# Low parts of an adjacency block in one VectorE operation, and another order of the work around the last block's landing

## What was changed

Each block's low part is made by one operation of 8 tiles in place of one of 5 and one of 3 tiles, and it stands behind the scale of the next block; the maximum of the block after that stands behind it. The maximum of the first layer's weights (slot 8) becomes a batch of its own, ahead of the last block's, where it shared one with it. The last block's high and low parts are each made in two operations (tiles 0 to 3 and 4 to 6) with the zeroed diagonal tile between them. On TensorE, `second_product(1)` moves ahead of the last block's Gram matrix, `first_products(4)` behind the total, `second_product(5)` behind the sum of `f_ps`, and the low-part matmuls of the first two products behind `second_product(7)`.

```diff
-BATCHES = ((0,), (1,), (2,), (3,), (4,), (5,), (6,), (7, 8))
+BATCHES = ((0,), (1,), (2,), (3,), (4,), (5,), (6,), (8,), (7,))
...
             def zero_lo(r):
-                pool.wait_ge(at_lo_head, r + 1)
+                pool.wait_ge(at_lo, r + 1)
...
                 if r == M - 1:
-                    nc.scalar.activation(ATh[:, r, 0:r, :], A32[:, r, 0:r, :], ACT.Copy, scale=scale[:, slot(r):slot(r) + 1])
+                    nc.scalar.activation(ATh[:, r, 0:Q, :], A32[:, r, 0:Q, :], ACT.Copy,
+                                         scale=scale[:, slot(r):slot(r) + 1]).then_inc(at_hi_part, 1)
                     act.wait_ge(zeroed, 1)
                     nc.scalar.activation(AZh[:, r, :], A32z[:, :], ACT.Copy,
+                                         scale=scale[:, slot(r):slot(r) + 1]).then_inc(at_hi_part, 1)
+                    nc.scalar.activation(ATh[:, r, Q:r, :], A32[:, r, Q:r, :], ACT.Copy,
                                          scale=scale[:, slot(r):slot(r) + 1]).then_inc(at_hi, 1)
...
             split_degrees(3)
             batch_total(6)
-            second_product(0)
+            second_products(0)
+            batch_total(7)
             adjacency_gram(7)
             split_degrees(4)
-            first_products(4)
-            batch_total(7)
-            first_products(5)
-            first_products(6)
-            first_products(7)
+            batch_total(8)
+            for t in tiles(1):
+                first_products(t)
             split_degrees(5)
-            second_product(1).then_inc(hw_done, 1)
             second_product(2)
             split_degrees(6)
             second_product(3).then_inc(hw_done, 1)
             split_degrees(7)
             second_product(4)
-            second_product(5).then_inc(hw_done, 1)
             pe.wait_ge(f_col, 1)
             nc.tensor.matmul(f_ps, ones_bf[:, :], squares_bf[:, 1:2, 1], start=True, stop=True).then_inc(f_sum, 1)
+            second_product(5).then_inc(hw_done, 1)
             second_product(6)
 
             for t in (0, 1):
-                product(0, t, [0])
+                bank_free(0, t)
+                product_wait(t)
+                h, l = adjacency(0, t, 0)
+                pe.wait_ge(z_hi, z_ready(0, 0))
+                nc.tensor.matmul(y_tile(0, t), h, Zh[0][:, 0, :], start=True, stop=False)
+                nc.tensor.matmul(y_tile(0, t), l, Zh[0][:, 0, :], start=False, stop=False)
             second_product(7).then_inc(hw_done, 1)
+            for t in (0, 1):
+                h, l = adjacency(0, t, 0)
+                pe.wait_ge(z_lo, z_ready(0, 0))
+                nc.tensor.matmul(y_tile(0, t), h, Zl[0][:, 0, :], start=False, stop=False)
...
-            def adjacency_lo_head(r):
-
-                low_part(r, head_tiles(r)).then_inc(at_lo_head, 1)
-
-            def adjacency_lo_rest(r):
-
-                low_part(r, rest_tiles(r)).then_inc(at_lo, 1)
+            def adjacency_lo(r):
+
+                low_part(r, slice(0, M)).then_inc(at_lo, 1)
 
             def last_adjacency_lo():
                 r = M - 1
-                dve.wait_ge(at_hi, r + 1)
+                dve.wait_ge(at_hi_part, 1)
+                nc.vector.scalar_tensor_tensor(ATl[:, r, 0:Q, :], A32[:, r, 0:Q, :], scale[:, slot(r):slot(r) + 1],
+                                               ATh[:, r, 0:Q, :], ALU.mult, ALU.subtract)
+                dve.wait_ge(at_hi_part, 2)
                 nc.vector.scalar_tensor_tensor(AZl[:, r, :], A32z[:, :], scale[:, slot(r):slot(r) + 1], AZh[:, r, :], ALU.mult,
                                                ALU.subtract).then_inc(at_lo_last, 1)
-                low_part(r, slice(0, r)).then_inc(at_lo, 1)
+                low_part(r, slice(Q, r)).then_inc(at_lo, 1)
...
             batch_scale(1)
-            adjacency_lo_head(0)
+            adjacency_lo(0)
             batch_maximum(2)
-            adjacency_lo_rest(0)
             batch_scale(2)
...
             batch_scale(5)
-            adjacency_lo_head(4)
+            adjacency_lo(4)
             batch_maximum(6)
-            adjacency_lo_rest(4)
+            batch_maximum(7)
             batch_scale(6)
-            adjacency_lo_head(5)
-            batch_maximum(7)
-            adjacency_lo_rest(5)
+            adjacency_lo(5)
             batch_scale(7)
-            adjacency_lo_head(6)
-            adjacency_lo_rest(6)
+            batch_maximum(8)
+            batch_scale(8)
+            adjacency_lo(6)
```

More of the change, by code:

```diff
@@ L42 @@
 ROOT_BYTE = 94.9
-HEAD = 5
-BATCHES = ((0,), (1,), (2,), (3,), (4,), (5,), (6,), (7, 8))
+BATCHES = ((0,), (1,), (2,), (3,), (4,), (5,), (6,), (8,), (7,))
 def build(nc, x, adj_t, w0, bias, w1, out):
@@ L140, in build @@
         (w0_landed, w1_landed, bias_landed, out_landed, consts, ident_made, dve_step, w0_ready, w1_ready,
-         gram, gram_max, total, scaled, zeroed, at_hi, at_lo, at_lo_head, at_lo_last, zd_hi, zd_lo, diag_hi, diag_lo,
+         gram, gram_max, total, scaled, zeroed, at_hi, at_hi_part, at_lo, at_lo_last, zd_hi, zd_lo, diag_hi, diag_lo,
          ln_var, ln_sd, ln_shift, xn_first, xn_act, xn_pool, xn_dve, xT_done, hT_hi, hT_lo,
@@ L146, in build @@
          result_made) = (sem(n) for n in """w0_landed w1_landed bias_landed out_landed consts ident_made dve_step w0_ready
-         w1_ready gram gram_max total scaled zeroed at_hi at_lo at_lo_head at_lo_last zd_hi zd_lo diag_hi diag_lo
+         w1_ready gram gram_max total scaled zeroed at_hi at_hi_part at_lo at_lo_last zd_hi zd_lo diag_hi diag_lo
          ln_var ln_sd ln_shift xn_first xn_act xn_pool xn_dve xT_done hT_hi hT_lo
@@ L502, in bank_free, with product_wait @@
                     pe.wait_ge(r_made, r_count(3, t))
+            def product_wait(t):
+                pe.wait_ge(at_hi, t + 1)
+                pe.wait_ge(at_lo, t + 1)
+                pe.wait_ge(zd_hi, min(t + 1, M - 1))
+                pe.wait_ge(zd_lo, min(t + 1, M - 1))
             def product(p, t, ks):
@@ L753, in batch_scale @@
                 root_byte(scale[:, s], total_ps[:, s], SCALE_BYTE).then_inc(scaled, 1)
[L755 to L759, removed]
             def low_part(r, ks):
@@ L816, in _ @@
             batch_scale(1)
-            adjacency_lo_head(0)
+            adjacency_lo(0)
             batch_maximum(2)
-            adjacency_lo_rest(0)
             batch_scale(2)
-            adjacency_lo_head(1)
+            adjacency_lo(1)
             batch_maximum(3)
-            adjacency_lo_rest(1)
             batch_scale(3)
-            adjacency_lo_head(2)
+            adjacency_lo(2)
             batch_maximum(4)
-            adjacency_lo_rest(2)
             batch_scale(4)
-            adjacency_lo_head(3)
+            adjacency_lo(3)
             batch_maximum(5)
-            adjacency_lo_rest(3)
             batch_scale(5)
-            adjacency_lo_head(4)
+            adjacency_lo(4)
             batch_maximum(6)
-            adjacency_lo_rest(4)
+            batch_maximum(7)
             batch_scale(6)
-            adjacency_lo_head(5)
-            batch_maximum(7)
-            adjacency_lo_rest(5)
+            adjacency_lo(5)
             batch_scale(7)
-            adjacency_lo_head(6)
-            adjacency_lo_rest(6)
+            batch_maximum(8)
+            batch_scale(8)
+            adjacency_lo(6)
             dve.wait_ge(scaled, len(BATCHES))
```

## The program it belongs to

```python
h = relu(layernorm(x))
A = adj * (1 - eye); deg = A.sum(axis=1); dinv = where(deg > 0, 1/sqrt(deg), 0)
L = -(dinv[:, None] * A * dinv[None, :])
T1 = L @ h; T2 = 2 * L @ T1 - h
x = x + h @ Ws[0] + T1 @ Ws[1] + T2 @ Ws[2] + bias
h = relu(layernorm(x))
x = x + concat(h, adj@h, adj@adj@h, adj@adj@adj@h, and the three once more) @ W1
```

## Baseline

| | |
|---|---|
| time, median of 3 runs | 94.69 us (94.36 to 94.76) |
| time of the profiled execution | 95.03 us |
| its span, slowest core (core 4) | 93.3 us (92.1 to 93.3 over the cores) |
| TensorE matmul busy | 86.6 us (93%) |
| VectorE busy | 57.4 us (62%) |
| ScalarE busy | 40.0 us (43%) |
| chain that ended last | TensorE 71%, DMA 16%, VectorE 2% |

### One profiled run, no edit

The page is one execution under the profiler, slowest core; times in us unless marked ns, Lnnn a source line. Parts: engine busy times, 40 slices in busy tenths (PEclk is TensorE's granted clock), DMA queues, the critical chain, the costliest instruction groups (busy, mean ns, idle before and its releaser), DMA issues.

```text
span 93.3 us, 3106 instructions; the slowest of 8 cores (92.1 to 93.3 us)
## 1 busy us (share of the span) xinstructions
PE 86.6 (93%) x1272; PEld 73.7 (79%) x1272; DVE 57.4 (62%) x228; ACT 40.0 (43%) x84; POOL 19.7 (21%) x52
## 2 busy tenths in 40 slices
PE   0999999897996999999999999999999999999990
PEld 0334457885974999999999749868999999999990
DVE  2270679997977955797989856413595195504211
ACT  6000598995746920165002279388263063300000
POOL 3000323445200399930002008134000000000000
PEclk9999999999999999999999999999999999999999
DMA  1979999971000000000000000000000000000331
GB/s 47 237 164 308 288 328 332 331 274 32 7 0 0 0 7 0 0 11 0 0 11 0 0 0 11 0 0 0 7 0 0 7 0 0 7 0 0 88 92 52
DMA packets 3038, 6.16 MB, mean 66 GB/s; under 512 B 336, under 2 KB 1616, under 8 KB 3024
## 3 DMA queue, kind: packets, MB, share of 16 engines
q1 hardware_dynamic: 3024, 5.97, 21.5%
HBM read 5.44 MB, written 0.52 MB: 64 GB/s over the span
## 4 chain that ended last, share of the span: by engine, by line
PE 71%; DMA 16%; SPq 6%; DVE 2%; issue 1%; ACT 0%
DMA A<-in_adj_dram 16%; PE psW L518 9%; PE psW L521 8%; PE psW L519 8%; SPq L204 5%; PE psT L521 5%; PE psT L518 5%; PE psT L519 5%; PE psY L518 4%; PE psY L521 4%; PE psY L519 4%; PE psW L434 3%; PE psY L533 2%; PE psY L539 1%; PE psY L534 1%; PE psW L554 1%
## 5 line engine op out<-in xcount | busy, mean ns | idle before, releaser
L518 PE MATMUL psW<-Zh,ATh 128*128 128x128 f16 x132 | 24.0, 219 | 0.0
L521 PE MATMUL psW<-Zl,ATh 128*128 128x128 f16 x132 | 24.0, 219 | 0.0
L519 PE MATMUL psW<-Zh,ATl 128*128 128x128 f16 x132 | 24.0, 219 | 0.0
L518 PEld LDWEIGHTS psW<-Zh,ATh 128*128 128x128 f16 x132 | 12.9, 98 | 0.1
L521 PEld LDWEIGHTS psW<-Zl,ATh 128*128 128x128 f16 x132 | 12.9, 98 | 0.1
L519 PEld LDWEIGHTS psW<-Zh,ATl 128*128 128x128 f16 x132 | 12.9, 98 | 0.0
L460 PE MATMUL psW<-idle_src,ident_bf 128*128 128x512 bf16 x30 | 10.4, 490 | 2.6 <-ACT ident_bf L341 2.6
L518 PE MATMUL psT<-Zh,ATh 128*128 128x128 f16 x72 | 12.5, 219 | 0.0
L519 PE MATMUL psT<-Zh,ATl 128*128 128x128 f16 x72 | 12.5, 219 | 0.0
L521 PE MATMUL psT<-Zl,ATh 128*128 128x128 f16 x72 | 12.5, 219 | 0.0
L763 DVE SCALAR_TENSOR_TENSOR ATl<-A,scale,ATh 128x640 f16<-128x640 f32 (+3 forms) x16 | 12.1, 766 | 0.0
(11 more groups left out here) (194 smaller groups left out, 205.9 us busy)
## 6 DMA issues: line engine op xcount, KB each, us to landing
A<-in_adj_dram SPq DMA_DIRECT2D x8, 512.0 KB, 11.0
x_in<-in_x_dram SPq DMA_DIRECT2D x2, 256.0 KB, 3.2
out_dram<-result SPq DMA_DIRECT2D x8, 64.0 KB, 1.7
w_in<-in_L_gnn_weight_dram SPq DMA_DIRECT2D x1, 448.0 KB, 15.3
w_in<-in_L_gnn_Ws_dram SPq DMA_DIRECT2D x1, 192.0 KB, 7.2
bias_b<-in_L_gnn_bias_dram SPq DMA_DIRECT2D x1, 64.0 KB, 14.8
```

Of the source, the lines that this page charges most:

```text
L518: nc.tensor.matmul(y_tile(p, t), h, z[:, k, :], start=first, stop=False)
L519: nc.tensor.matmul(y_tile(p, t), l, z[:, k, :], start=False, stop=False)
L521: last = nc.tensor.matmul(y_tile(p, t), h, zl[:, k, :], start=False, stop=(k == M - 1 and (p != 2 or t % 2 == 1)))
```

## Expected

VectorE was taken to set the pace up to a practically unmoved last scale, TensorE the end; 0.2, perhaps 0.3 us saved on TensorE's wait come off 94.69 us, giving 94.5 us, range 94.0 to 95.1.

## Measured

Slower: a run takes 0.57% more time than it did.

With the change the kernel takes 95.31 us (median of 22 runs, 95.09 to 101.08) against 94.81 us before (22 runs beside them, 94.31 to 98.16). The ratio is 1.0057, 95% interval 1.0038 to 1.0076: slower by about 0.5 us, where 94.5 us was forecast, with a range of 94.0 to 95.1.

The account below looks back on a forecast made before the run.

Parts of the forecast that it names:

- A round of VectorE takes about 1.82 us: VectorE, scale to scale per block: 0.07 + 1.19 (low part in one operation) + 0.56 (maximum's start to scale) us.
- The five longer rounds are eaten by 0.60 us of idle time ahead of the last maximum: VectorE: block 6's scale moves from 21.26 to 21.75, idle time absorbs it, last scale at 23.65, practically unchanged from 23.67.
- the forecast's sum: VectorE, block 1's scale at 12.64 to the last scale, forecast at 23.65 after five rounds and the single-block maximum at 23.1.
- Behind the last scale the change costs what it saves: VectorE after the last scale: one low part replacing two saves about 0.1 us, splitting the last block costs it again.
- 0.2 us come off where the first product waits for the state's low part: TensorE: second product fills its 0.19 us wait for the state's first low part; 0.2, perhaps 0.3 us come off.
- The strongest way named for the other side: VectorE rounds each cost 0.1 us more than summed; last scale slips about 0.5 us, kernel 95.2 us; slower given 0.15.

## Review

### Why the prediction was wrong

The forecast was 94.5 us; the kernel got slower by 0.57%, to 95.31 us. The main cause is the low part made in one operation: put alone into the kernel before, it took 95.35 us against 94.76 (ratio 1.0065, 1.0037 to 1.0093) and moved the last block's scale back by 0.84 us.

- **A round of VectorE takes about 1.82 us.** Right. It took 1.82 us in every round from block 1's scale to block 6's that had no landing wait, and 1.63 before. Cut in two, the low part had a second half that started 0.20 us behind the start of the maximum and filled the time that TensorE needs for the total. In one operation the scale starts 0.55 us behind the start of the maximum (0.27 of it idle), so 0.35 us that had been filled are empty per block, and the joining saves only 0.16 (1.20 us from the start of the low part to the start of the maximum, in place of 0.79 and 0.57 for the two halves). That is the 0.19 us by which a round grew.
- **The five longer rounds are eaten by 0.60 us of idle time ahead of the last maximum.** This step failed. The idle time was real on the profiled slowest core, whose last block landed late, and the forecast took it for the kernel's slack. In none of the other seven cores of that trace of the kernel before did VectorE wait ahead of the last maximum. In five of them it ran its rounds from block 2 on without a pause up to the last scale, which came 10.34 to 10.37 us behind block 1's; the late core needed 11.03. With the change every core without a landing wait needs 11.14 to 11.15 us. So the forecast's sum (23.65 - 12.64 = 11.01 us) was near what came, the 0.13 us that it lacked being mostly the weights' own scale, which has no term in it (2.02 us from block 6's scale to the last, where it had 1.90). But it was compared with the one core that had little to lose: from its 11.03 us to 11.14 is 0.11. The others lost 0.80 us: 0.50 up to block 6's scale, as forecast (0.49), and 0.30 from there to the last, where they had no idle time to give. They then became the slowest as easily as the late ones: the mean span of a core rose by 0.69 us (92.40 over 24 runs to 93.09 over 21), the mean span of the slowest core by 0.54 (93.06 to 93.60). The low parts in two operations again, with all else of the change kept, brought the round back to 1.63 us, the last scale 0.56 us forward and the mean span down by 0.42.
- **Behind the last scale the change costs what it saves.** Wrong by 0.21 us (3.46 us from the last scale to the degrees' root before, 3.67 after). VectorE's part was as forecast (its last low part ended 2.97 us behind the last scale, 3.04 before). But GpSimd's zeroed copy of block 6 was now released by the whole low part, not by its first operation of five tiles. It took 0.88 us where it had been 0.61 to 0.64, and TensorE, which works in order, had about 1 us of other work queued between it and the last block's low-part degrees. With one piece of that work, `second_product(3)`, moved ahead of the wait the stretch took 3.39 us (and the kernel 95.03 us, not clear of noise). The forecast had no term for the copy, neither for its later start and its length nor for the queue behind it.
- **0.2 us come off where the first product waits for the state's low part.** Right: from the first matmul of the first product to the third matmul of column 1 it took 1.26 us before and 1.05 (in some cores up to 1.14) after.
- **The sum.** 0.80 + 0.21 - 0.21 is 0.80 us for a core that waits for no landing; the mean core lost 0.69. The strongest way named for the other side gave the right size, 95.2 us, but by luck: it rested on rounds 0.1 us longer than forecast, which they were not.

Why the copy took 0.88 us is read from the rows; no run tested it alone. In the kernel before, the copy took 0.63 us beside a low part of VectorE (core 0):

```profile
23.76 0.63 POOL L228 TENSOR_SCALAR_AFFINE_SELECT AZl<-ATl 128x128 f16<-128x128 f16 x1 [0.78 <-DVE ATl L763]
```

In the slow case VectorE's 512-column operation, with both inputs in SBUF, had started at 25.26 us, 0.01 us ahead of GpSimd's at 25.27. GpSimd's ended at 26.15, about 0.15 us behind VectorE's (26.00). With the wide operation put behind the maximum, block 5's copy met a 1024-column operation and took 1.34 us; again it ended 0.15 us behind VectorE's (25.77 and 25.62; core 1 of that run):

```profile
24.35 1.27 DVE L770 SCALAR_TENSOR_TENSOR ATl<-A,scale,ATh 128x1024 f16<-128x1024 f32 x1
...
24.43 1.34 POOL L227 TENSOR_SCALAR_AFFINE_SELECT AZl<-ATl 128x128 f16<-128x128 f16 x1 [1.60 <-DVE ATl L770]
```

In one core of the changed kernel's profiled execution the two started as close together (24.90 and 24.91) and the outcome was the other: the copy took 0.29 us, VectorE's operation 0.85 instead of 0.74, and that core alone reached the root 3.47 us after the last scale:

```profile
24.90 0.85 DVE L780 SCALAR_TENSOR_TENSOR ATl<-A,scale,ATh 128x512 f16<-128x512 f32 x1
24.91 0.29 POOL L227 TENSOR_SCALAR_AFFINE_SELECT AZl<-ATl 128x128 f16<-128x128 f16 x1 [1.38 <-DVE ATl L770]
...
26.96 0.17 DVE L851 SCALAR_TENSOR_TENSOR root_in<-psY,back 128x8 f32<-128x8 f32 x1 [0.42 <-PE psY L455]
```

The Trainium skill, "SBUF — State Buffer", section "Who interferes with whom", states that a VectorE instruction with two SBUF inputs contends with a GpSimd instruction that reads SBUF, and that issue order decides which of the two blocks. The trace agrees that the copy can wait for VectorE's operation to end (0.88 and 1.34 us). It does not show the rule of issue order: in the core with 0.29 us VectorE's recorded start is the earlier one too.

What stays open: whether the weights' batch of its own is worth anything; with the low parts cut in two, the rest of the change left the last scale 0.24 us later than in the kernel before; with the low parts in one operation it came 0.04 us earlier (11.14 against 11.18 us). The batch was not tried alone. Open too is why one core of eight had the short copy.

### What to carry to other kernels

Idle time on the slowest core of one trace is slack only if the other cores have it too: read the same rows on every core before a longer stretch is hidden in it. An operation cut in two can be there to fill another engine's answer time, so joining the halves has to be priced by the answer time that it uncovers (0.35 us here, once per block), and not only by the overhead that it saves (0.16 us). When the release of a side engine's work moves later, price its own length beside what its neighbour runs then (GpSimd's copy took 0.29 to 1.34 us here), and all that stands behind it in the waiting engine's queue.

### What the runs showed of the hardware

In some cores TensorE's granted clock fell for a while. Of the kernel before, one of 200 core records shows it (mean clock 0.982 in a run of 96.47 us); of the changed kernel none of 176, save cores 4 to 7 in the run of 101.08 us; with the one operation alone 1 of 80, with the low parts in two operations again 4 of 80, and with the wide operation behind the maximum 22 of 32. With the low parts in two operations again, on core 4, in windows of 1 us (window, its us, busy us and instructions of PE, PEld, DVE, ACT and POOL, then the granted clock, DMA share, GB/s):

```profile
25.00:26.00 1.00, 0.84 (x12) 0.59 (x11) 1.00 (x3) 1.00 (x3) 0.00 (x0) 1.00 0.00 0
26.00:27.00 1.00, 0.81 (x9) 0.47 (x9) 0.54 (x5) 0.21 (x1) 0.00 (x0) 1.00 0.00 0
27.00:28.00 1.00, 0.65 (x4) 0.54 (x4) 0.86 (x7) 0.00 (x0) 0.00 (x0) 0.93 0.00 0
28.00:29.00 1.00, 1.00 (x4) 0.53 (x3) 0.53 (x3) 0.74 (x3) 0.00 (x0) 0.50 0.00 0
...
30.00:31.00 1.00, 1.00 (x9) 0.72 (x8) 1.00 (x4) 1.00 (x4) 0.00 (x0) 0.50 0.00 0
```

TensorE was busy 0.84, 0.81 and 0.65 of three windows, and from 28 us on it worked at 0.50, the 1.2 GHz level, for a little over 3 us; a 128-column matmul of the first product took 0.31 us there where it takes 0.22. From the first product's first matmul to column 1 this core needed 1.81 us where the others needed 1.05, and its span was 93.6 us. Other cores of the same execution had shares as low or lower in the same part of the kernel and kept the full clock (core 1: 0.65, 0.75 and 0.89; core 7: 0.65, 0.65 and 0.97), so these rows do not show what made it fall. They show what it costs: about 0.87 us in this core up to column 1's matmul (0.76 in that stretch, 0.11 in the one ahead of it), about what the change itself cost a core (0.80).
